# Epsilon and offset of pairs 4 to 15 on VectorE, GpSimd keeps only the power

### What does this kernel compute?

```python
def _layernorm(x, axis=-1, eps=1e-05):
    m = jnp.mean(x, axis=axis, keepdims=True)
    v = jnp.var(x, axis=axis, keepdims=True)
    return (x - m) / jnp.sqrt(v + eps)

h = jnp.maximum(_layernorm(x, axis=-1), 0.0)      # x: 4096 x 256
deg = jnp.sum(adj, axis=1, keepdims=True) + 1e-05  # adj: 4096 x 4096
h_neigh = (adj / deg) @ h
out = h_neigh @ W_neigh.T + b_neigh + h @ W_self.T + b_self
result = x + jax.nn.relu(out)
```

### What does the change do?

For pairs 4 to 15 VectorE adds the epsilon right after the statistics, GpSimd raises to -0.5, and VectorE makes the offset in one operation after it has split the next unit. Three of the four GpSimd operations of a pair go; VectorE gets two more. The semaphores `s_minus` and `s_norm` go, and `s_var` and `s_first` count all pairs.

```diff
-            def norm(p):
-
+            def power(p):
                 cols = slice(2 * p, 2 * p + 2)
-                pool.wait_ge(s_mv, p + 2)
-                nc.gpsimd.tensor_tensor(rstd[:, cols], mv[:, cols, 1], consts[:, 0, :], ALU.add).then_inc(s_rstd, 1)
-                pool.wait_ge(s_rstd, 2 * p - 2)
+                pool.wait_ge(s_var, p + 2)
                 nc.gpsimd.tensor_tensor(rstd[:, cols], rstd[:, cols], consts[:, 1, :], ALU.pow).then_inc(s_rstd, 1)
-                nc.gpsimd.tensor_tensor(shift[:, cols], mv[:, cols, 0], consts[:, 2, :], ALU.mult).then_inc(s_minus, 1)
-                pool.wait_ge(s_rstd, 2 * p - 1)
-                pool.wait_ge(s_minus, p - 3)
-                nc.gpsimd.tensor_tensor(shift[:, cols], shift[:, cols], rstd[:, cols], ALU.mult).then_inc(s_norm, 1)
...
-            for n, value in enumerate((LN_EPS, -0.5, -1.0)):
-                nc.gpsimd.memset(consts[:, n, :], value).then_inc(s_consts, 1)
+            nc.gpsimd.memset(consts[:, 1, :], -0.5).then_inc(s_consts, 1)
...
-                        norm(p)
+                        power(p)
...
             def make_h(p):
 
-                if p < 4:
-                    act.wait_ge(s_first, p)
-                else:
-                    act.wait_ge(s_norm, p - 3)
+                act.wait_ge(s_first, p)
...
-            def first_variances(cols, n):
+            def variances(cols, n):
...
-            def first_offsets(cols, n):
+            def offsets(cols, n):
...
                 for p in range(4, PAIRS):
                     if s == norm_at[p]:
                         pair_statistics(p)
+                        variances(slice(2 * p, 2 * p + 2), p + 2)
+                    if s == norm_at[p] + 1:
+                        offsets(slice(2 * p, 2 * p + 2), p + 2)
```

More of the change, by code:

```diff
@@ L133, in gnn_layer @@
         s_warm = sem("warm_zeroed")
-        s_var = sem("first_tiles_variances")
-        s_first = sem("first_pairs_offsets")
+        s_var = sem("variances_ready")
+        s_first = sem("offsets_ready")
         s_above = sem("first_tiles_above_mean")
@@ L147, in gnn_layer @@
         s_rstd = sem("rstd_step_done")
-        s_minus = sem("minus_means_ready")
-        s_norm = sem("norm_ready")
         s_h = sem("h_pair_ready")
@@ L300, in add_x @@
                 pool.dma_start(out[:, rows, :], own[:, :, :], accum_op=ALU.add).then_inc(s_final, 16)
-            for n, value in enumerate((LN_EPS, -0.5, -1.0)):
-                nc.gpsimd.memset(consts[:, n, :], value).then_inc(s_consts, 1)
+            nc.gpsimd.memset(consts[:, 1, :], -0.5).then_inc(s_consts, 1)
             make_fold(0)
-            pool.wait_ge(s_consts, 3)
+            pool.wait_ge(s_consts, 1)
             for n, cols in enumerate((slice(0, 1), slice(1, 2), slice(2, 4), slice(4, 6), slice(6, 8))):
@@ L625, in _ @@
             statistics((0,), 1)
-            first_variances(slice(0, 1), 1)
+            variances(slice(0, 1), 1)
             first_above_mean(0)
@@ L632, in _ @@
             nc.vector.bn_aggr(mv[:, 1, :], stats[:, 1, :]).then_inc(s_mv, 1)
-            first_variances(slice(1, 2), 2)
+            variances(slice(1, 2), 2)
             first_above_mean(1)
@@ L636, in _ @@
             pair_statistics(1)
-            first_variances(slice(2, 4), 3)
+            variances(slice(2, 4), 3)
             split_h(0)
-            first_offsets(slice(2, 4), 3)
+            offsets(slice(2, 4), 3)
             split_unit(1)
@@ L642, in _ @@
             pair_statistics(2)
-            first_variances(slice(4, 6), 4)
+            variances(slice(4, 6), 4)
             split_h(1)
             pair_statistics(3)
-            first_offsets(slice(4, 6), 4)
-            first_variances(slice(6, 8), 5)
+            offsets(slice(4, 6), 4)
+            variances(slice(6, 8), 5)
             for s in range(3, S):
@@ L652, in _ @@
                 if s == 3:
-                    first_offsets(slice(6, 8), 5)
+                    offsets(slice(6, 8), 5)
                 for p in range(4, PAIRS):
```

### What does the profiler show before the change?

How to read it: one execution, slowest core, us unless ns; L and a number is a source line. 1 busy time by engine, 2 the same in 40 slices (tenths; PEclk the granted TensorE clock), 3 DMA queues, 4 the chain that set the end, 5 groups by cost and what they waited for, 6 DMA issues and landing times.

```text
span 404.8 us, 5682 instructions
## 1 busy us (share of the span) xinstructions
PE 400.7 (99%) x1928; PEld 337.2 (83%) x1928; DVE 356.3 (88%) x476; ACT 266.3 (66%) x384; POOL 79.1 (20%) x106
## 2 busy tenths in 40 slices
PE   8999999999999999999999999999999999999997
PEld 5788888888888888888888888888888888888886
DVE  4999999899999699997998895999659889569993
ACT  4877677537962469659919775982966696289601
POOL 3587775601000101100100010001000101000000
PEclk9999999999999999999999999999999999999999
DMA  8999999877998699988595789679956978923301
GB/s 305 407 374 399 301 304 319 254 228 204 244 316 242 156 257 289 332 291 259 200 291 173 204 205 307 213 213 247 260 182 213 273 213 230 311 98 121 52 2 52
DMA packets 28796, 96.57 MB, mean 239 GB/s; under 512 B 3168, under 2 KB 4704, under 8 KB 28768
## 3 DMA queue, kind: packets, MB, share of 16 engines
q1 hardware_dynamic: 22720, 75.64, 51.9%
q0 software_dynamic: 5472, 19.93, 25.1%
q10 hardware_dynamic: 576, 0.66, 0.5%
HBM read 92.01 MB, written 7.86 MB: 247 GB/s over the span
## 4 chain that ended last, share of the span: by engine, by line
PE 96%; DMA 2%; DVE 1%; POOL 0%; issue 0%; DVEq 0%; ACTq 0%; POOLq 0%
PE banks L740 79%; PE banks L792 6%; PE banks L811 5%; PE banks L757 2%; PE banks L756 2%; PE banks L758 2%; DMA x_sb<-x_in 2%; PE banks L772 0%; PE banks L773 0%; PE banks L774 0%; DVE x_sb L706 0%; PE banks L825 0%; DVE adj_lo L483 0%; POOL rstd L308 0%; DVE stats L440 0%; PE banks L829 0%
## 5 line engine op out<-in xcount | busy, mean ns | idle before, releaser
L483 DVE TENSOR_TENSOR adj_lo<-adj_raw,adj_hi 128x1024 fp32r<-128x1024 f32 x127 | 153.7, 1214 | 23.5 <-ACT adj_hi L333 23.3
L333 ACT ACTIVATE adj_hi<-adj_raw 128x1024 fp32r<-128x1024 f32 x127 | 133.1, 1058 | 13.6 <-PE banks L740 11.4
L740 PE MATMUL banks<-adj_hi,h_hi 128*128 128x512 f32 x472 | 126.9, 390 | 0.0
L740 PE MATMUL banks<-adj_lo,h_hi 128*128 128x512 f32 x472 | 126.3, 389 | 0.1
L740 PE MATMUL banks<-adj_hi,h_lo 128*128 128x512 f32 x472 | 126.2, 389 | 0.0
L363 ACT ACTIVATE ht<-shared 32x512 fp32r<-32x512 f32 x128 | 80.7, 631 | 42.9 <-PE banks L792 32.8
L499 DVE TENSOR_TENSOR total<-total,adj_raw 128x1024 f32<-128x1024 f32 x89 | 108.3, 1217 | 0.0
L740 PEld LDWEIGHTS banks<-adj_lo,h_hi 128*128 128x128 f32 x472 | 88.5, 188 | 18.8 <-DVE adj_lo L483 0.5
L740 PEld LDWEIGHTS banks<-adj_hi,h_lo 128*128 128x128 f32 x472 | 88.6, 188 | 18.6
L740 PEld LDWEIGHTS banks<-adj_hi,h_hi 128*128 128x128 f32 x472 | 87.7, 188 | 17.9 <-ACT adj_hi L333 0.3
L280 POOL DMA_DIRECT2D total<-adj_in x12 | 10.3, 860 | 120.1 <-PE banks L740 112.0
(11 more groups left out here) (84 smaller groups left out, 337.1 us busy)
## 6 DMA issues: line engine op xcount, KB each, us to landing
adj_raw<-adj_in SPq DMA_DIRECT2D x128, 512.0 KB, 5.4
total<-adj_in POOLq DMA_DIRECT2D x17, 512.0 KB, 6.9
shared<-adj_in POOLq DMA_DIRECT2D x14, 512.0 KB, 8.0
x_sb<-x_in SPq DMA_DIRECT2D x14, 256.0 KB, 8.0
rows_out<-x_in SPq DMA_DIRECT2D x7, 512.0 KB, 6.5
rows_out<-shared POOLq DMA_DIRECT2D x7, 512.0 KB, 9.2
x_sb<-x_in ACTq DMA_DIRECT2D x1, 256.0 KB, 6.2
shared<-w_neigh SPq DMA_DIRECT2D x1, 256.0 KB, 9.5
```

What stands on the lines that cost most here:

```text
L333: nc.scalar.activation(adj_hi[:, s % RING, :, :], adj_raw[:, s % RAW, :, :], ACT.Copy).then_inc(s_hi, 1)
L483: nc.vector.tensor_tensor(adj_lo[:, r, :, :], adj_raw[:, s % RAW, :, :], adj_hi[:, r, :, :].bitcast(F32), ALU.subtract).then_inc(s_lo, 1)
L740: done = nc.tensor.matmul(banks[:, MAIN[q][k], :], m[:, j, k * P:(k + 1) * P], part[:, r, a, :], start=(j == 0 and stage == 0), stop=False)
```

### How fast was the old version?

| what | before |
|---|---|
| time, median of 3 runs | 406.66 us (406.08 to 502.31) |
| the profiled execution's own time | 406.56 us |
| its span | 404.8 us |
| PE busy | 400.7 us (99%) |
| DVE (VectorE) busy | 356.3 us (88%) |
| ACT (ScalarE) busy | 266.3 us (66%) |
| POOL (GpSimd) busy | 79.1 us (20%) |
| share of PE in the chain that ended last | 96% |
| DVE busy in 20:30, 30:40, 40:50, 50:60 us | 9.93 us of 10 in each |
| POOL busy in the same four stretches | 8.14, 7.52, 7.66, 7.65 us |

### What was predicted before the run?

It took TensorE, busy for 99% of the span, to bound the kernel. From 406.7 us it added 1.5 for TensorE's wait and took off 0.3 for a quieter GpSimd: about 407.8 us, between 406.2 and 409.6.

### What happened to the run time?

New time over old: 1.0017, so close to no change.

The changed kernel takes 407.12 us (median of 18 runs, 406.56 to 408.26), the kernel before 406.32 us (18 runs beside them). The ratio is 1.0017 with a 95% interval of 1.001 to 1.0023: 0.7 us slower, small and clear of noise. (The 502.31 us of before is one disturbed run, which the ratio leaves out.) The profiled execution of the changed kernel took 408.26 us, the slowest of its 18; its span of 406.5 us is 1.7 us over that of before, so it shows the cost large.

What follows compares the result with a forecast made beforehand.

Steps and rivals of the forecast that it cites:

- TensorE bounds the stage, and VectorE is the engine without room: Where pairs are normalised: TensorE, busy 99% of the span, never waits; VectorE is busy for 9.93 of every 10 us.
- The two operations cost 0.30 to 0.38 us a pair, 3.6 to 4.6 us in all: On VectorE, twelve pairs: epsilon 169 ns and offset 174 ns per pair, with some overlap and a wait on its own result.
- Waits on GpSimd are near zero, since the power takes 1.32 us and VectorE has 1.7 us of splitting to do: In each moved pair: GpSimd's power, 1.32 us, ends within the 1.7 us or more VectorE splits before asking for it.
- 1.37 us of idle and 1.2 us of lead absorb the first 2.6 us: VectorE's 1.37 us idle before unit 29 and its thinnest lead over TensorE, 1.2 us at units 32 and 33, absorb 2.6 us.
- TensorE loses 1.0 to 2.0 us, and gets nothing back: Around units 30 to 33: the remaining 1.0 to 2.0 us become a TensorE wait that nothing behind it gives back.
- A quieter GpSimd shortens VectorE's operations and returns 0.3 us: On VectorE: slightly shorter operations beside a less loaded GpSimd may return 0.3 us.

### Why the prediction held, and where its terms did not

The kernel before took 406.3 us and the changed one 407.1 us, 0.7 us more (ratio 1.0017, 1.001 to 1.0023). The main cause: VectorE, the fullest engine behind TensorE while pairs are normalised, got 24 small operations, about 3.5 us. It comes too late with the low parts of the units that close the first two blocks, where its lead over TensorE is thinnest, and TensorE, busy for 99% of the span, waits there (0.32 and 0.64 us in the trace of the slowest execution) and never makes it good. In the five traces in which TensorE has to wait for VectorE there and its clock stays full, the span is VectorE's start of the low part of unit 32, the one that closes the second block, plus 312.3 to 312.4 us. Three runs show it: the operations alone, unused, put into the kernel before, cost a ratio of 1.0039 (1.0026 to 1.0052); the changed kernel with two VectorE additions (2.27 us) left out is back at 406.50 us beside 406.49; 48 more spare operations on top, 3.3 us of VectorE, bring it to 410.9 us.

The forecast was 407.8 us, 406.2 to 409.6, with 0.96 for within 2%. Step by step:

- *TensorE bounds the stage, and VectorE is the engine without room.* Right.
- *The two operations cost 0.30 to 0.38 us a pair, 3.6 to 4.6 us in all.* Slightly too much for the changed kernel. From unit 1 to unit 28 VectorE needed 66.34 us before and 69.81 after, in the trace without a wait for GpSimd: 3.47 us, 0.29 a pair. The rows give 169 and 158 ns for one, but the next operation begins 0.07 us after an offset's start. The epsilon costs about 0.22: it begins 0.28 us after the start of the aggregation whose result it waits for, where the next operation used to begin after 0.17, it holds VectorE for 0.07 to 0.08, and the operation behind it takes 0.60 us from start to start where it took 0.57. The Trainium skill (Perfetto Trace Analysis, Optimizing Scalar/DVE Operations) gives about 60 ns of engine time as the data-access overhead of a VectorE operation on SBUF, and about twice that as the latency in a profile; the 0.07 and 0.16 us of these small operations are near both.
- *Waits on GpSimd are near zero, since the power takes 1.32 us and VectorE has 1.7 us of splitting to do.* This step failed for one pair. It compared two durations and left out what stands ahead of the power in GpSimd's program: a transfer that may only be issued when the one before has landed. At pair 14 GpSimd waited 4.03 us for that, and VectorE stood 0.61 us. The trace of the kernel before had shown the wait, 3.39 us. In a second trace of the changed kernel GpSimd waited 2.64 us and VectorE not at all; with three more GpSimd operations a pair VectorE's wait grew to 3.27 us and the kernel took 410.9 us. With the transfer put behind the power the wait was gone, but the kernel, at 406.76 us, was still 1.0016 (1.0007 to 1.0025) of before: a part in some executions, not the main cause.
- *1.37 us of idle and 1.2 us of lead absorb the first 2.6 us.* Right. By the traces VectorE may start unit 32 at 92.4 us without cost, 1.1 us after its start in the kernel before: the lead at unit 33, 1.23 us, less the 0.15 us from VectorE's end to TensorE's start.
- *TensorE loses 1.0 to 2.0 us, and gets nothing back.* The mechanism is right, the size too large for the usual execution: the spans rose by 0.4 and 1.7 us in two traces, the median by 0.8. The sum took the middle of a bound; with 3.5 us added and about 2.5 absorbed it would have been 1.0. Its terms, 406.7 + 1.5 - 0.3, also make 407.9 and not 407.8.
- *A quieter GpSimd shortens VectorE's operations and returns 0.3 us.* Near in size, and not true of GpSimd's load in general. With the 24 operations put into the kernel before, GpSimd as it was, VectorE needed 70.06 us from unit 1 to unit 28, 3.72 over before; with three GpSimd operations a pair gone, 3.47. The 0.25 us lie in VectorE's operation behind the epsilon, 0.02 to 0.04 us longer in the 11 pairs in which GpSimd began its own addition beside it, and not in the one in which GpSimd stood behind a transfer. In the kernel before, that addition began 0.16 to 0.18 us after VectorE's operation, which ran no longer for it (1.11 us from start to start at pair 12, and 1.10 at pair 14, where GpSimd did nothing beside it); only at pair 15, where a GpSimd operation of 0.18 us began 0.05 us ahead, did it take 1.14. So next to nothing of before was won back; the change avoids what its own operations would have met. Three other GpSimd operations a pair, put behind the power, left VectorE's pace as it was: 61.09 us from unit 1 to unit 25, for 61.11. The forecast had no row for its 0.3 us, so that the size is near is in part luck.

Left open: why single executions of the changed kernel spread more (406.56 to 408.26 us, in nine further runs 406.71 to 408.75; before 405.91 to 407.07 apart from the one disturbed). In eight traces VectorE starts unit 1 between 9.37 and 10.02 us, which the kernel before can absorb before unit 29 and the changed one cannot. That fits, but no run isolated it. And the kernel before with the 24 unused operations took 408.12 us, the median of five runs, while its trace, of an execution of 407.48 us, accounts for 0.9 us over before.

### What carries over to other kernels?

A change that moves small operations onto an engine next to the bottleneck is priced by that engine's lead at its tightest place: follow both engines unit by unit and find where the lead is thinnest; the busy share of the stage doesn't tell. Up to the lead the cost is nothing, behind it one for one. And when a fast engine is made to wait for one result of a slow one, look at everything in the slow engine's program ahead of that result, transfers above all, and put the result first.

### What did the runs show of the hardware?

A long wait of TensorE can cost more than itself. With three unused GpSimd operations a pair added to the changed kernel, TensorE waited 2.80 us before unit 30, and 0.8 us after it had begun again the granted clock fell from its 2.4 GHz level towards the 1.2 GHz level: 0.61 and 0.54 on average over two stretches of 2 us (matmuls of 0.63 us for 0.39).

```profile
92.00:94.00 2.00, 2.00 (x7) 1.61 (x6) 2.00 (x3) 0.11 (x1) 0.00 (x0) 0.61 1.07 346
94.00:96.00 2.00, 2.00 (x6) 1.56 (x5) 2.00 (x3) 0.48 (x1) 0.00 (x0) 0.54 0.80 236
```

The twelve matmuls of that unit took 4.42 us (91.63 to 96.05) for 2.85 (91.72 to 94.57) in the changed kernel with 48 unused VectorE operations added, whose clock stayed full behind a wait of 3.03 us. Of the 1.6 us only 0.6 reached the end of the span: in the other kernel TensorE waited another 0.60 us for VectorE before unit 32, in this one it no longer had to. The fall didn't follow from the length of the wait alone, and it comes and goes between executions: with the 48 operations the mean clock was 0.995 in the two longest of five (411.41 and 411.70 us) and 0.999 or 1.0 in the others, with the GpSimd operations 0.996 in two of four.

The power on GpSimd took 1.07 us in some pairs and 1.60 in others, by what VectorE did beside it. In the changed kernel's timeline, 1.60 stands where VectorE had just begun a 1.22 us addition (at 38.07 us), 1.07 where it did the short `h_lo` first (at 33.99 us). Both end 0.63 to 0.65 us after VectorE has gone on to its next operation, at 39.21 and 34.59 us:

```profile
34.17 1.07 POOL L250 TENSOR_TENSOR rstd<-rstd,consts 128x2 f32<-128x2 f32 x1 [4.08 <-DVE rstd L441]
38.24 1.60 POOL L250 TENSOR_TENSOR rstd<-rstd,consts 128x2 f32<-128x2 f32 x1 [3.00 <-DVE rstd L441]
```

The Trainium skill (SBUF — State Buffer, Who interferes with whom) says that a VectorE operation with two SBUF inputs contends with a GpSimd operation that reads SBUF, and that the order of issue decides which of them blocks. The traces fit that: where VectorE's operation began first, GpSimd's power is longer and VectorE's pace the same. Where a GpSimd addition of 0.2 us began 0.03 us ahead of it, VectorE's operation was 0.02 to 0.04 us longer. No run isolates the cause of either.
